# Redistributing a depthwise convolution over VectorE, ScalarE and GpSimd, with a new order of the feed-forward half

### What is the reference?

```python
def bit_linear(x, w):
    xq = x + stop_gradient(act_quant(x) - x)        # scale 127 / max|x| of the token
    wq = w + stop_gradient(weight_quant(w) - w)     # to -1, 0, 1
    return einsum('bsd,hd->bsh', xq, wq)

h = bit_linear(layernorm(x), w1)                    # 256 -> 1024
h = depthwise_conv1d(h.transpose(0, 2, 1), conv_w, conv_b).transpose(0, 2, 1)   # 3 taps along the tokens
h = silu(h)
out = x + bit_linear(h, w2)                         # 1024 -> 256
```

### Which lines change?

Chunk 0 is copied out of PSUM by ScalarE and gets all three taps on GpSimd (`pooled_taps`). Chunk 4 keeps its left tap on VectorE; the five left taps of `SIDE` stay ScalarE's. `output_scale` moves from VectorE to ScalarE, and the maximum that `hidden_scale` starts from goes to PSUM in place of SBUF. The steps of a chunk get semaphores of their own, `put_o` and `contract` go by halves, and the turn and the passage are written in a new order on every engine.

```diff
+POOLED = (0,)
 SIDE = (1, 2, 3, 5, 6)
+PLAIN = (4,)
...
+        p_psum = [sem(f"p_psum_{c}") for c in range(HC)]
+        tap_mid = [sem(f"tap_mid_{c}") for c in range(VC)]
+        tap_right = [sem(f"tap_right_{c}") for c in range(VC)]
...
@@ scalar
+            def copy_pooled(b, c):
+                act.wait_ge(p_psum[c], b + 1)
+                wait(act, s["pooled"], len(POOLED) * (b - 1) + POOLED.index(c) + 1)
+                nc.scalar.activation(pooled_in, bank[c % 4][:, :], ACT.Copy).then_inc(s["pooled_in"], 1)
...
+            def output_scale(b, r):
+                act.wait_ge(s["hs_chain"], 2 * b + 1)
+                nc.scalar.activation(ht[:, r, 4, :], ht[:, r, 1, :], ACT.Copy,
+                                     scale=wscale[:, 1:2]).then_inc(s["out_scale"], 1)
...
@@ gpsimd
+            def pooled_taps(b, c):
+                n = len(POOLED) * b + POOLED.index(c)
+                u, row = pooled_in, pre[:, c % 4, :]
+                pool.wait_ge(s["pooled_in"], n + 1)
+                wait(pool, silu_ready[(c // 2 + 2) % 4], b + c // 4)
+                nc.gpsimd.tensor_scalar(row, u, cws[:, c, 1:2], cb[:, c:c + 1], ALU.mult,
+                                        ALU.add).then_inc(s["pooled_mid"], 1)
+                wait(pool, s["pooled"], n)
+                nc.gpsimd.tensor_scalar(pooled_tap[:, 1:T], u[:, 0:T - 1], cws[:, c, 0:1], 1.0, ALU.mult,
+                                        ALU.mult).then_inc(s["pooled_left"], 1)
+                pool.wait_ge(s["pooled_mid"], n + 1)
+                pool.wait_ge(s["pooled_left"], n + 1)
+                nc.gpsimd.tensor_tensor(row[:, 1:T], row[:, 1:T], pooled_tap[:, 1:T], ALU.add).then_inc(s["pooled_left_in"], 1)
+                pool.wait_ge(s["pooled_left_in"], n + 1)
+                nc.gpsimd.tensor_scalar(pooled_tap[:, 0:T - 1], u[:, 1:T], cws[:, c, 2:3], 1.0, ALU.mult,
+                                        ALU.mult).then_inc(s["pooled_right"], 1)
+                pool.wait_ge(s["pooled_right"], n + 1)
+                nc.gpsimd.tensor_tensor(row[:, 0:T - 1], row[:, 0:T - 1], pooled_tap[:, 0:T - 1],
+                                        ALU.add).then_inc(s["pooled"], 1)
...
@@ vector, hidden_scale
-                V.tensor_reduce(ht[:, r, 0, :], bank[4][:, :].rearrange("p (t k) -> p t k", k=P), AX_X,
+                V.tensor_reduce(bank[4][:, 0:TT], bank[4][:, :].rearrange("p (t k) -> p t k", k=P), AX_X,
...
-                V.tensor_scalar(ht[:, r, 4, :], ht[:, r, 1, :], wscale[:, 1:2], None, ALU.mult).then_inc(s["hs_chain"], 1)
...
@@ vector, feed after
+                if live[2]:
+                    left_outer(i + 2, 4)
+                    right_outer(i + 2, 4)
+                    right_outer(i + 2, 6)
+                if live[1]:
+                    round_hidden(i + 1, 1 - par, 1)
+                    round_hidden(i + 1, 1 - par, 2)
+                if live[2]:
+                    find_top(i + 2, par)
+                if live[3]:
+                    for c in range(1, 4):
+                        right_outer(i + 3, c)
+                if live[1]:
+                    round_hidden(i + 1, 1 - par, 3)
+                if live[2]:
+                    hidden_scale(i + 2, par)
+                if live[3]:
+                    right_outer(i + 3, 5)
+                if live[2]:
+                    round_hidden(i + 2, par, 0)
```

More of the change, by code:

```diff
@@ L72, in stages @@
 def stages(i):
-    return {k: not isinstance(i, int) or 0 <= i + k < B for k in range(-1, 4)}
+    return {k: not isinstance(i, int) or 0 <= i + k < B for k in range(-4, 6)}
 def wait(eng, sem, value):
@@ L232, in _, with turn_rows @@
             sp.dma_start(cb[:, :], conv_b).then_inc(s["conv_in"], 16)
-            for b in range(B):
+            def turn_rows(b):
                 sp.wait_ge(s["x_lo_ready"], b + 1)
@@ L237, in _, with store @@
                                        x_half[:, :, :, :].rearrange("p a t d -> p (a t d)")).then_inc(s["xt_ready"], 16)
-            for b in range(B - 1):
+            def store(b):
                 sp.wait_ge(s["out_ready"], b + 1)
                 sp.dma_start(out[b, :, :].rearrange("(t p) d -> p t d", p=P), h1[:, b, :, :]).then_inc(s["out_done"], 16)
+            turn_rows(0)
+            turn_rows(1)
+            turn_rows(2)
+            turn_rows(3)
+            turn_rows(B - 4)
+            turn_rows(B - 3)
+            turn_rows(B - 2)
+            turn_rows(B - 1)
+            store(0)
+            store(1)
+            store(2)
+            store(3)
+            store(B - 4)
+            store(B - 3)
+            store(B - 2)
             for t in range(0, TT, 2):
@@ L459, in spread_scale, with contract @@
                 mm.then_inc(s["hs_psum"], 1)
[L461 to L470, removed]
+            def contract(b, r, u):
+                pe.wait_ge(s["hid_rounded"], 4 * b + 4)
+                wait(pe, o_copied[u], b)
+                if b == 0:
+                    pe.wait_ge(s["h1_ready"], 2 * B)
+                for t in (2 * u, 2 * u + 1):
+                    o = bank[6 + u][:, (t % 2) * D:(t % 2 + 1) * D]
+                    for c in range(HC):
+                        mm = nc.tensor.matmul(o, hid_q[r][:, c, t * P:(t + 1) * P], w2t[:, c, :],
+                                              start=(c == 0), stop=(c == HC - 1))
+                mm.then_inc(o_psum[u], 1)
             def contract_last():
@@ L483, in contract_last, with feed @@
                         if q == HC // 2 - 1:
-                            mm.then_inc(s["o_psum"], 1)
-            def feed(i, par, rows_left=False):
+                            mm.then_inc(s["last_psum"], 1)
+            def feed(i, par):
                 live = stages(i)
[L490 to L496, removed]
+                if live[2]:
+                    expand(i + 2, 4)
+                if live[-1] and i - 1 < B - 1:
+                    contract(i - 1, 1 - par, 1)
+                if live[2]:
+                    expand(i + 2, 5)
                 if live[1]:
@@ L535, in _ @@
[L535 to L552, removed]
@@ L553, in _ @@
-            convolve(1)
-            feed(0, 0, rows_left=True)
-            for i in range(1, B - 2):
+                    convolve(i + 2)
+                if live[0] and i < B - 1:
+                    contract(i, par, 0)
+                if live[3]:
+                    for c in range(4):
+                        expand(i + 3, c)
+            gather_values(B - 2, 0, 0)
+            for c in range(SC):
+                score_cols(B - 1, c)
+            gather_values(B - 2, 0, 1)
+            expand(0, 0)
@@ new lines, in _ @@
+            expand(0, 1)
+            gather_values(B - 2, 0, 2)
+            expand(0, 2)
+            turn_y(B - 2, 0, 0)
+            for c in range(3, 6):
+                expand(0, c)
+            gather_values(B - 2, 0, 3)
+            project(B - 2, 0)
+            turn_y(B - 2, 0, 1)
+            expand(0, 6)
+            gather_values(B - 1, 1, 0)
+            expand(0, 7)
+            project(B - 2, 1)
+            expand(1, 0)
+            gather_values(B - 1, 1, 1)
+            expand(1, 1)
@@ new lines, in _ @@
+            gather_values(B - 1, 1, 2)
+            expand(1, 2)
+            convolve(0)
+            gather_values(B - 1, 1, 3)
+            turn_y(B - 1, 1, 0)
+            expand(1, 3)
+            expand(1, 4)
+            turn_y(B - 1, 1, 1)
+            expand(1, 5)
+            project(B - 1, 0)
+            project(B - 1, 1)
+            expand(1, 6)
+            turn_top(0)
+            expand(1, 7)
+            spread_scale(0, 0)
+            convolve(1)
+            for c in range(4):
+                expand(2, c)
@@ L556, in _ @@
+            for i in range(B + 1):
                 feed(i, i % 2)
-            feed(B - 2, 0)
             contract_last()
@@ L690, in put_o @@
[L690 to L702, removed]
-                    if c in SIDE:
-                        left_tap(b, r, c)
-                    if c < VC:
-                        middle_tap(b, r, c)
@@ L708, in silu, with left_tap @@
[L708 to L712, removed]
+            def left_tap(b, c):
+                if b == 0:
+                    act.wait_ge(s["conv_ready"], 1)
+                act.wait_ge(p_psum[c], b + 1)
+                wait(act, side_added[c], b)
+                nc.scalar.activation(side[SIDE.index(c)][:, 1:T], bank[c % 4][:, 0:T - 1], ACT.Copy,
+                                     scale=cws[:, c, 0:1]).then_inc(side_ready[c], 1)
@@ new lines, in copy_last, with silu @@
+            def copy_last(b):
+                act.wait_ge(p_psum[VC], b + 1)
+                wait(act, s["conv_psum"], b)
+                nc.scalar.activation(p_copy[:, :], bank[VC % 4][:, :], ACT.Copy).then_inc(s["p_copied"], 1)
+            def silu(b, r, q):
+                if b < 2:
+                    act.wait_ge(s["y_psum"], TT * (B - 1 + b))
+                    act.wait_ge(s["wq_ready"], 2)
```

(256 more changed lines are left out.)

250 lines of the change are left out of this document (105 added, 145 removed).

### What does the profiler show before the change?

How to read it: one execution, slowest core, us unless ns; L and a number is a source line. 1 busy time by engine, 2 the same in 40 slices (tenths; PEclk the granted TensorE clock), 3 DMA queues, 4 the chain that set the end, 5 groups by cost and what they waited for, 6 DMA issues and landing times.

```text
span 318.9 us, 3863 instructions
## 1 busy us (share of the span) xinstructions
PE 258.7 (81%) x1287; PEld 155.2 (49%) x1287; DVE 244.0 (77%) x413; ACT 202.5 (64%) x336; POOL 156.9 (49%) x147
## 2 busy tenths in 40 slices
PE   1937799999999999979957589787977878697264
PEld 0702276767767667666613245442534426244153
DVE  4769733877878778655299789998899988979673
ACT  3502722587687876958997688849498495876201
POOL 2000523269797897857483942373623636345402
PEclk9999999999999999995995979999899979979859
DMA  6500000001230321303012040010010100101103
GB/s 223 229 0 0 1 2 0 0 0 23 46 68 2 68 41 25 68 0 66 3 26 39 0 67 2 0 66 1 2 66 0 66 3 23 43 1 68 59 7 132
DMA packets 22212, 12.24 MB, mean 38 GB/s; under 512 B 17216, under 2 KB 21568, under 8 KB 21936
## 3 DMA queue, kind: packets, MB, share of 16 engines
q1 hardware_dynamic: 22192, 11.99, 14.0%
HBM read 3.60 MB, written 4.19 MB: 24 GB/s over the span
## 4 chain that ended last, share of the span: by engine, by line
PE 44%; DVE 37%; ACT 9%; issue 5%; POOL 2%; DMA 1%; SPq 0%; DVEq 0%; ACTq 0%; POOLq 0%
PE bank L343 9%; DVE pre L1128 6%; PE bank L431 6%; PE bank L366 6%; DVE r L1136 6%; DVE y_norm L1163 5%; DVE hid_q L1163 4%; PE bank L329 4%; PE bank L468 3%; PE bank L328 3%; DVE ht L1149 3%; PE bank L308 3%; DVE pre L1121 2%; PE bank L353 2%; ACT hid L716 2%
## 5 line engine op out<-in xcount | busy, mean ns | idle before, releaser
L431 PE MATMUL bank<-xs_t,w1t 128*128 128x512 f16 x256 | 70.9, 424 | 18.4 <-ACT hid L719 14.0
L814 POOL TENSOR_TENSOR hid<-hid,count 128x1024 f32<-128x1024 f32 x16 | 37.5, 2361 | 39.2 <-ACT hid L596 39.2
L431 PEld LDWEIGHTS bank<-xs_t,w1t 128*128 128x128 f16 x256 | 26.2, 107 | 56.4 <-ACT hid L719 17.4
L869 POOL TENSOR_TENSOR pre<-pre,wa 128x511 f32<-128x511 f32 x24 | 30.0, 1267 | 35.3 <-DVE pre L1128 31.3
L687 ACT ACTIVATE pre<-bank,cb,cws 128x512 f32<-128x512 f32 x56 | 44.1, 787 | 1.1 <-PE bank L431 0.3
L1128 DVE SCALAR_TENSOR_TENSOR pre<-bank,cws,pre 128x511 f32<-128x511 f32 x56 | 39.8, 745 | 6.5 <-ACT pre L687 5.9
L716 ACT ACTIVATE hid<-pre 128x1024 f32<-128x1024 f32 (+1 forms) x32 | 33.0, 1032 | 13.0 <-POOL pre L869 4.6
L1136 DVE TENSOR_REDUCE r<-hid 128x512 f32<-128x4096 f32 x8 | 35.4, 4419 | 5.4 <-ACT hid L719 5.4
L343 PE MATMUL bank<-v_blk,hid 128*128 128x68 f32 x256 | 35.7, 299 | 2.4 <-DVE y_norm L1030 2.3
L343 PEld LDWEIGHTS bank<-v_blk,hid 128*128 128x128 f32 x256 | 34.7, 214 | 5.6 <-DVE y_norm L1030 3.0
L366 PE MATMUL bank<-wp,y_t 128*128 128x256 f32 x128 | 32.4, 383 | 0.0
(11 more groups left out here) (147 smaller groups left out, 480.5 us busy)
## 6 DMA issues: line engine op xcount, KB each, us to landing
out<-h SPq DMA_DIRECT2D x7, 512.0 KB, 2.8
hid<-in_w SPq DMA_DIRECT2D x2, 1024.0 KB, 7.6
wa<-in_w_attn SPq DMA_DIRECT2D x1, 768.0 KB, 4.6
out<-h SPq DMA_DIRECT2D x2, 256.0 KB, 3.0
wp<-in_w_proj SPq DMA_DIRECT2D x1, 256.0 KB, 8.8
emb<-in_emb SPq DMA_DIRECT2D x1, 128.0 KB, 2.2
r<-in_ck SPq DMA_DIRECT2D x2, 64.0 KB, 2.0
xs_t<-x_half SPq DMA_TRANSPOSE x8, 4.3
```

The source lines that it names most:

```text
L431: mm = nc.tensor.matmul(bank[c % 4][:, :], w1t[:, j, c * P:(c + 1) * P], xs_t[:, b, a, :, j, :], start=(j == 0 and a == 0), stop=(j == DC ...
L814: nc.gpsimd.tensor_tensor(e, e, count[:, r:r + 1, :].broadcast_to([P, 2, T]), ALU.mult).then_inc(s["weighted"], 1)
L869: nc.gpsimd.tensor_tensor(pre[:, c % 4, 1:T], pre[:, c % 4, 1:T], side[SIDE.index(c)][:, 1:T], ALU.add).then_inc(s["side_added"], 1)
```

### How long did it take before?

| | |
|---|---|
| time, median of 3 runs | 318.93 us (318.74 to 319.01) |
| the profiled execution's own time | 320.69 us |
| its span | 318.9 us, 3863 instructions |
| PE, PEld busy | 258.7 us (81%), 155.2 us (49%) |
| DVE busy | 244.0 us (77%) |
| ACT busy | 202.5 us (64%) |
| POOL busy | 156.9 us (49%) |
| chain that ended last | PE 44%, DVE 37%, ACT 9%, issue 5%, POOL 2% |

### Did it help?

The kernel now needs 8.7% less time.

The changed kernel takes 291.22 us (median of 4 runs, 289.84 to 292.32) against 318.97 us of the kernel before (4 runs). The ratio is 0.9128, with a 95% interval of 0.9079 to 0.9178: 27.8 us faster. The profiled execution took 292.16 us, and its span is 290.4 us.

A forecast was written before the change was run, and what follows sets the result against it. The prediction took VectorE to bound the feed-forward half, with TensorE next after the change. From 318.9 us it took 17 us for the turns and 3 us for the passage, giving 299.0 us, range 291 to 308.

The forecast's parts named there:

- VectorE bounds the turns: Feed-forward half: VectorE is busy 17.1 and 17.5 us of an 18.6 us turn and bounds the kernel.
- 3.1 us leave VectorE, so the turn is 2.6 us shorter: Feed-forward turns: two taps and the output scale leave VectorE, whose turn falls to about 14.3 us.
- The two taps (1.5 us): Feed-forward turns: chunk 0's left and right taps leave VectorE, at about 0.74 us each.
- The output scale was priced at 1.6 us a turn: Feed-forward turns: moving the four-element scale saves VectorE 1.62 us in the mean, seemingly waiting on GpSimd.
- The path then passes to TensorE, turns near 16.0 us: Feed-forward turns: TensorE's 15.5 us mean plus about half a microsecond of waits sets the turn, 2.6 us less.
- ScalarE, forecast unchanged: Feed-forward turns: ScalarE loses one middle tap and gains one copy and the small scale, no change.
- 3 us in the passage: Passage: VectorE is busy only 9.8 of 20 us; interleaving chunks gives back part, taken as 3 us.
- The 17: Feed-forward turns: 2.6 us less a turn over six and a half turns makes 17 us.
- GpSimd comes late for chunk 0: Turns: GpSimd's five-operation chain delays SiLU and TensorE's bank, 0.4 us more a turn, 322 us; slower given 0.04.

### Why was the prediction right, and where it was not?

**Main cause.** The kernel is 27.8 us faster for two reasons. The new order makes the passage 12.3 us shorter, and no less with chunk 0's taps back on VectorE (12.8 us). The five measured turns after it go from 19.5 to 15.7 us each because the new order and an early release of chunk 0's bank of PSUM come together: ScalarE's 0.57 us copy takes chunk 0 out of the bank in place of VectorE's taps. With the output scale on VectorE throughout, the four combinations are: old order with old division 319 us; the new order, with chunk 0's taps on VectorE behind its maximum over the hidden channels, 317.1 us; chunk 0 moved to ScalarE and GpSimd in the old order 325.3 us; both 290.1 us. In the new order TensorE starts a turn with chunk 4, which needs chunk 0's bank. If chunk 0's taps stand on VectorE behind the 4.4 us maximum, TensorE waits 4.1 us a turn for them and the turn takes 20.6 us; freed by the copy, TensorE works beside the maximum and the turn takes 15.7 us. That the release counts, and not only the work, is shown by a kernel in which every engine had the same operations as after and only chunk 4 waited longer: 314.7 us, turns of 20.5 us. In it the granted clock was 0.92 and TensorE's work took 1.4 us more of the turn than after, 15.9 against 14.5 us; the rest of the 4.8 us is TensorE's idle time. What in the new order shortens the passage, the interleaving or the semaphore for each chunk, no run separates.

**"VectorE bounds the turns": right, but less than half of the story.** Of the turn's 19.5 us VectorE was busy for 17.4 (87.2 us in 97.4 us), so it had 2.0 us of idle time, and TensorE's largest wait there was 9.8 us in five turns for chunk 7's SiLU. After the change VectorE's work does weigh on the turn: two extra reductions of 0.69 us on it, which hold no bank, took most turns from 15.7 to 16.9 us and the time to 295.1 us.

**"3.1 us leave VectorE, so the turn is 2.6 us shorter": the step that failed in its reasoning.** VectorE's work fell by 2.7 us a turn (17.4 to 14.8, where 14.3 was forecast), and the turn by 3.8, more than the work. The two taps (1.5 us) were priced as work. Back on VectorE behind the maximum they cost 27 us in all, most of it because of the bank that they held; on VectorE ahead of the maximum, where TensorE gets the bank early, the same taps left a time of 300.2 us. As work they are worth 1.4 us a turn (17.15 to 15.7). The output scale was priced at 1.6 us a turn. Put back on VectorE in the new order it takes 0.57 us in most turns and the time is 290.1 us against 291.2 us, no loss; in the old order, taking it off VectorE made the kernel 1% faster. The prediction had no term for the place of an operation in its engine's order, only for its length.

**"The path then passes to TensorE, turns near 16.0 us": the size right, the engine wrong.** The turn is 15.7 us, with VectorE at 14.8, TensorE at 14.5, ScalarE at 14.3. TensorE's work stayed below its forecast 15.5 us, and its granted clock was 1.00 (the higher of its levels, 2.4 GHz) through the turns. Before, it had been 0.91 in the second stretch that was read; there twelve matmuls of the expansion behind a wait of 2.35 us took 4.45 us, where twelve behind a wait of 1.71 us had taken 2.76. In the turns after, TensorE's longest wait was 0.9 us. ScalarE, forecast unchanged, got 0.6 us more a turn (13.7 to 14.3). The turn before was 19.5 us in the mean and not 18.6: the second stretch that was read was cut at 18.6 us, while the turn that it stands in took 20.1 from maximum to maximum. So 3.8 us were won in each of five turns and not 2.6 in six and a half.

**"3 us in the passage": the term that was mis-sized.** It is 12.3 us up to the second maximum and 12.5 us up to the third. The new order does it with no help of the moved work: with the old division of work it reached the third maximum at 189.3 us, against 189.9 with the new one and 202.4 before. VectorE's idle time in the passage before, 10 of 20 us, was in the rows, and only a third of it was counted.

**The end, not forecast: 2.8 us lost.** The last batch but one is contracted whole behind the last batch's scales, 32 matmuls in 6.2 us, where half of it (16 in 3.4 us) had gone ahead of them.

**The number was in part luck.** Between the spans 12.3 us were won up to the second maximum and 16.2 behind it; 3 and 17 had been forecast. The 17 came out near because a larger gain in fewer turns (18.9 us) met the 2.8 us lost at the end, which no step had. The miss of the passage alone, 9.3 us, is more than the 8 us between the forecast and the lower end of its range; without the loss at the end the time would have been about 288.4 us, below that range (an estimate, 291.2 - 2.8).

**"GpSimd comes late for chunk 0", the way to the slow side: didn't happen here, and is real.** GpSimd needs 4.7 us for the chunk, not 5.4, and its tap with the bias, over 512 elements, takes 767 ns. The Trainium skill, page "GPSIMD Engine Reference", section 3.1 on elementwise work, gives 768 ns for a tight loop over 512 elements at its best. The trace agrees. In the old order the same chain made the kernel 1.7% slower: SiLU waited for GpSimd's additions for 13.3 us of the passage where it had been 5.8.

### What carries over to other kernels?

Before an operation is moved off the busiest engine, ask which buffer it releases and what stands ahead of it in that engine's queue: its price can be the wait of whoever needs the buffer, here 4.1 us a turn for 1.5 us of work. A short copy that frees a PSUM bank early, or the same operation put ahead of the long one, gave most of it back here. And try an order and a division of work together: the new order with the taps behind the maximum was worth under 1%, with them ahead of it 5.9%; the new division in the old order made the kernel slower; and both together gave 8.7%.

### What did the runs show of the hardware?

A four-element operation on VectorE can last until the GpSimd operation beside it ends. In the kernel before the output scale, SBUF to SBUF, took 0.20 to 2.18 us, and 0.20 us in the last batch, where GpSimd was idle. VectorE's row and GpSimd's at the same time:

```profile
228.82 2.18 DVE L1149 TENSOR_SCALAR ht<-ht,wscale 128x4 f32<-128x4 f32 x1
```

```profile
228.62 2.35 POOL L877 TENSOR_TENSOR h<-h,o_copy 128x1024 f32<-128x1024 f32 x1
```

VectorE's ends at 231.00 us and GpSimd's at 230.97. In the new order with the scale alone back on VectorE it lasts from 213.35 to 213.92 us, and GpSimd's additions end at 213.89. Other operations weren't held: the maximum took 4.42 us with GpSimd busy beside it, and the small `tensor_scalar` ahead of the scale, with its input now in PSUM, 0.16 us each time (0.17 to 0.46 us from SBUF before). The Trainium skill, page "SBUF — State Buffer", section "Who interferes with whom", says that VectorE and GpSimd share a pair of SBUF ports, that a `tensor_scalar` may use the pair, with the later of two such operations blocked until the first is done, and that on trn2 a `tensor_reduce` never contends. These rows agree on both.
